# Interleaving two sequences' scatter columns with each other and the expert loads, and moving decay products into the expert steps

### Which function is being tuned?

```python
x = x + attn0(_layernorm(x))
# experts: N = 2048 tokens, E = 64, TOP_K = 8, C = 512
scores, idx = jax.lax.top_k(softmax(xn @ gate_w.T), TOP_K)
flat_e = idx.reshape(-1)
order = jnp.argsort(flat_e)
pos = jnp.arange(P) - starts[e_sorted]
xbuf = jnp.zeros((E, C, D)).at[e_sorted, pos].set(xn[tok_sorted], mode='drop')
y = silu(xbuf @ w_gate[e].T) * (xbuf @ w_up[e].T) @ w_down[e].T      # per expert
x = x + scatter_add(y_pair)
# layer 1 attention, per head h
diag_decay = jnp.where(idx >= 0, jnp.exp(-s * idx), 0.0)
qk = jnp.einsum('bhmd,bhnd->bhmn', qi, ki) * diag_decay
x = x + attn1(_layernorm(x))
x = x + ffn1(_layernorm(x))
```

### What does the change do?

Of the first of the two late sequences three columns instead of five are sent ahead of the last sequence's slots. Behind its first column, columns 1 and 2 of the last sequence are each followed by a row load (0 and 1), and from column 3 on each column is sent for both sequences, followed by one load. The warming matmuls go from 22 calls to 14 (two instructions each in the trace). The four decay products of D1 leave their place between the last sequence's routing and the experts; one stands at the end of the step of each of the experts 1 to 4. For that the second pair of experts is taken out of the loop.

```diff
             slots_known(pool, LATE[0])
-            for k in range(5):
+            for k in range(3):
                 scatter_column(pool, LATE[0], k)
             slots_known(pool, LATE[1])
...
             scatter_column(pool, LATE[1], 0)
-            scatter_column(pool, LATE[1], 1)
             early_sent(pool)
-            load_early(0)
-            load_early(1)
-            scatter_column(pool, LATE[1], 2)
-            scatter_column(pool, LATE[1], 3, range(1))
-            load_early(2)
-            scatter_column(pool, LATE[1], 3, range(1, TB))
-            scatter_column(pool, LATE[1], 4)
-            load_early(3)
-            for k in range(5, TOPK):
+            for k in range(1, 3):
+                scatter_column(pool, LATE[1], k)
+                load_early(k - 1)
+            for k in range(3, TOPK):
                 scatter_column(pool, LATE[0], k)
                 scatter_column(pool, LATE[1], k)
                 load_early(k - 1)
...
             early_sent(pe)
             column_sent(pe, 0)
-            keep_warm(bank[6], 22)
+            keep_warm(bank[6], 14)
             b_trans(0, 0)
...
                 turn(b, b < NB, b + 1 < NB, b > 0)
-            decay(D1, "decay1_exp", None, range(4))
...
                     b_down(e + 1, 1 - s)
+                    if isinstance(i, int) and i < 2:
+                        decay(D1, "decay1_exp", None, range(e - 1, e))
                     if isinstance(e, int) and e >= COMBINE_FROM:
                         d_combine(0, e - COMBINE_FROM)
...
             b_pair(0)
-            with dve.Fori(1, E // B2 - 3) as i:
+            b_pair(1)
+            with dve.Fori(2, E // B2 - 3) as i:
                 b_pair(i)
```

### Where does the old version spend its time?

The page is one execution under the profiler, slowest core; times in us unless marked ns, Lnnn a source line. Parts: engine busy times, 40 slices in busy tenths (PEclk is TensorE's granted clock), DMA queues, the critical chain, the costliest instruction groups (busy, mean ns, idle before and its releaser), DMA issues.

```text
span 1409.1 us, 28614 instructions
## 1 busy us (share of the span) xinstructions
PE 1299.1 (92%) x9260; PEld 1156.8 (82%) x9260; DVE 999.2 (71%) x2071; ACT 799.8 (57%) x1543; POOL 452.1 (32%) x490
## 2 busy tenths in 40 slices
PE   5888864999999998599999999999999999999998
PEld 4566643788888887489899899899999998998997
DVE  5688864777777776657677677676686676776655
ACT  4222313566666665346666666666666666666664
POOL 1076777310111012325324243261162253241110
PEclk9999986999999999799999999999999999999999
DMA  9994234899888988401000010010010010000000
GB/s 301 425 370 138 98 115 150 290 301 297 297 294 302 303 296 302 162 20 42 16 26 29 16 38 17 15 49 3 20 47 0 27 40 15 26 26 1 9 1 9
DMA packets 58383, 173.67 MB, mean 123 GB/s; under 512 B 10064, under 2 KB 26960, under 8 KB 56144
## 3 DMA queue, kind: packets, MB, share of 16 engines
q1 hardware_dynamic: 35952, 103.61, 20.7%
q0 software_dynamic: 21504, 67.13, 15.1%
q10 hardware_dynamic: 864, 2.12, 0.4%
HBM read 86.83 MB, written 85.98 MB: 123 GB/s over the span
## 4 chain that ended last, share of the span: by engine, by line
PE 61%; DMA 12%; issue 8%; DVE 7%; POOL 6%; ACT 4%; SPq 2%; another core or an unknown queue 0%; DVEq 0%; POOLq 0%; ACTq 0%
PE bank L850 18%; DMA experts<-in_moe_in 9%; PE bank L855 9%; PE bank L902 7%; PE bank L839 6%; POOL y_rows L436 5%; PE bank L885 4%; PE bank L875 4%; PE bank L943 3%; PE bank L886 2%; PE bank L876 2%; DVE experts L1575 1%; DVE experts L1562 1%; ACT experts_r L1027 1%; PE bank L768 1%
## 5 line engine op out<-in xcount | busy, mean ns | idle before, releaser
L850 PE MATMUL bank<-layer_r 128*128 128x256 f32 x2048 | 308.1, 288 | 9.4 <-issue 4.9
L1366 DVE TENSOR_TENSOR layer_r<-W,layer_r 128x1024 fp32r<-128x1024 f32 (+2 forms) x229 | 256.5, 1121 | 48.0 <-ACT layer_r L1185 48.0
L850 PEld LDWEIGHTS bank<-layer_r 128*128 128x128 f32 x2048 | 266.3, 191 | 14.1 <-issue 12.8
L1185 ACT ACTIVATE layer_r<-W 128x1024 fp32r<-128x1024 f32 (+2 forms) x226 | 221.7, 981 | 60.0 <-PE bank L902 37.2
L580 POOL TENSOR_TENSOR layer<-layer 128x256 f32<-128x256 f32 x120 | 87.4, 729 | 422.7 <-ACT layer L1260 422.2
L768 PE MATMUL bank<-experts_r 128*96 128x512 f32 x768 | 195.4, 404 | 2.8 <-DVE experts_r L1550 2.3
L550 POOL DMA_INDIRECT rows<-y_rows,sidx x128 | 169.3, 1322 | 56.5 <-issue 32.9
L855 PE MATMUL bank<-layer_r 128*128 128x256 f32 x1024 | 175.2, 283 | 0.0
L768 PEld LDWEIGHTS bank<-experts_r 128*96 128x96 f32 x768 | 122.1, 164 | 52.1 <-issue 6.1
L436 POOL DMA_INDIRECT y_rows<-W x128 | 129.0, 1008 | 62.6 <-issue 56.0
L855 PEld LDWEIGHTS bank<-layer_r 128*128 128x128 f32 x1024 | 145.6, 192 | 0.0
(11 more groups left out here) (143 smaller groups left out, 2283.2 us busy)
## 6 DMA issues: line engine op xcount, KB each, us to landing
y_rows<-D SPq DMA_DIRECT2D x32, 1024.0 KB, 39.2
experts<-y_rows POOLq DMA_DIRECT2D x64, 512.0 KB, 4.8
y_rows<-experts SPq DMA_DIRECT2D x64, 512.0 KB, 4.4
W<-in_w SPq DMA_DIRECT2D x32, 416.0 KB, 5.1
experts<-in_moe_in SPq DMA_DIRECT2D x64, 192.0 KB, 5.0
experts<-in_moe_down SPq DMA_DIRECT2D x64, 96.0 KB, 4.6
y_rows<-W POOLq DMA_INDIRECT x128, 2.4
rows<-y_rows,sidx POOLq DMA_INDIRECT x128, 3.3
```

What stands on the lines that cost most here:

```text
L850: pe.matmul(out, Whi1[s][:, c * step + at:c * step + at + P], x_[:, c, :], start=(n == 0 and c == 0 and x_ is hi), stop=False, skip_group_ ...
L1185: nc.scalar.activation(Whi1[i % 2][:, 0:W.shape[1]], W, ACT.Copy).then_inc(S["d_whi"], 1)
L1366: return nc.vector.tensor_tensor(dst, src, hi.bitcast(F32), ALU.subtract)
```

### How long did it take before?

| what | value |
|---|---|
| time, median of 3 runs | 1412.93 us (1412.92 to 1417.47) |
| the profiled execution's own time | 1411.06 us |
| its span | 1409.1 us |
| TensorE busy | 1299.1 us, 92% |
| VectorE busy | 999.2 us, 71% |
| ScalarE busy | 799.8 us, 57% |
| GpSimd busy | 452.1 us, 32% |
| mean granted TensorE clock | 0.973 |

### What did the forecast say?

GpSimd was taken to bound the kernel where the change acts. Of a 9 us head start, 5.3 us of holes less 0.7 us stays, about 4.6 us: 1408.3 us, 8 times in 10 between 1405.0 and 1412.2 us.

### What happened to the run time?

The edit hardly moved the run time (-0.27%).

| | before | after |
|---|---|---|
| median of 12 runs each | 1413.49 us (1410.37 to 1418.43) | 1410.37 us (1407.26 to 1415.95) |
| ratio, 95% interval | | 0.9973 (0.996 to 0.9986) |
| the profiled execution's span | 1409.1 us | 1405.3 us |
| TensorE busy | 1299.1 us | 1296.1 us |
| mean granted TensorE clock | 0.973 | 0.973 |

The kernel became faster by 0.27%, 3.8 us by the ratio and 3.1 us by the medians: within 0.5%, and clear of its own interval.

The account below looks back on a forecast made before the run.

Parts of the forecast that it names:

- step 2: From expert 2 on, GpSimd's stream decides; it gets shorter by 5.3 us of holes, less 0.7 us for the moved products.
- Step 1: Ahead of the experts, load 0 goes near 223.4 us and the first transposes near 228 us, 9 us early.
- Step 3: In the steps of experts 1 to 4 the decay products take 4.6 us of VectorE, which has idle time there.
- Step 4: Afterwards the expert loop paces itself, so the shift of about 4.6 us carries to the end.
- the forecast's way to the other side: Shorter warming and stalls ahead of experts 2 to 5 lower TensorE's clock, moved products hold up scatters and splits: 1415 us.

### Why the prediction held, and where it missed

The kernel was forecast at 1408.3 us, 4.6 us under the time before, by a head start of 9 us of which GpSimd's stream of scatters and row loads would leave 4.6. It took 1410.37 us, 3.1 us under the kernel before by the medians and 0.27% (0.14 to 0.4%) by the ratio. The time lay in the range, the side was right, and so was the outline: an early head start, most of it given back at the row loads, the rest kept to the end. By the medians the gain was a third smaller than forecast. In part that nearness was luck, as step 2 shows: the term that the forecast rested on came out at 1.09 us instead of 4.6.

In what follows the lead at an expert is how much sooner than before TensorE begins to transpose that expert's rows, counted in both kernels from the moment when the last sequence's slots become known (218 us), and an expert's step runs from its transposes to those of the next.

**The main cause.** The new order of scatters and loads, together with the shorter warming, made the kernel faster, and not the moved products: with order and warming changed and the decay products left in their old place, the ratio was 0.9983 (0.9968 to 0.9998); with the products moved alone it was 1.0013 (1.0001 to 1.0026). The order has an effect of its own: the kernel with the products moved and 22 warming calls took 1415.68 us in the old order and 1412.38 us in the new one, with a lead at the last expert of -0.92 and 1.19 us. The rest of the change's lead of 3.25 us there may be the cut of the warming to 14 calls, but the intervals with 14 and with 22 calls overlap, so its share stays open. The order sends only three columns ahead of the last sequence's slots, so expert 0's rows are asked for 5.64 us earlier (224.70 instead of 230.34 us) and TensorE takes them 7.94 us earlier. 3.0 us of it remain at expert 8, and 3.3 us at the last expert.

**Step 1, the head start of 9 us: right, 1 us too large.** Load 0, the row load of expert 0, was forecast at 223.4 us and went at 224.70. GpSimd had sent its three columns before the slots were known and stood idle for 0.90 us, and the first scatter of the last sequence took 1.57 us, beside VectorE's splits of weights. The warming took 4.81 us as forecast (4.9), and the transposes began at 229.19 us instead of near 228.

**Step 2, "GpSimd's stream decides, and gets shorter by 5.3 us, less 0.7 us for the moved products": this step failed, first in size.** The waits of 1.13 and 1.78 us ahead of loads 1 and 2 did vanish. But two moved products fell on scatters and stretched them from 0.97 us to 2.73 and 2.36 us, 3.15 us in place of the 0.7 us taken off. GpSimd's first scatter after the slots were known also began 0.57 us later than before (219.12 against 218.55 us), and took 0.60 us more than the forecast's 0.97. That leaves 4.6 - 2.45 - 0.57 - 0.60 = 1.0 us: the last load with scatters ahead of it, that of expert 6, went 1.09 us earlier. With the products moved behind the scatters the two slow scatters were gone, and that load went 3.04 us sooner still after the slots: the collision is real and has that size.

**Step 2 failed in kind, too.** TensorE's lead isn't the stream's: it was 3.0 us at expert 8, while the stream's end had gained 1.1. Between the issue of a load and its transposes lie also the transfer and the clock, and the forecast had a term for neither. The load of expert 4 was issued 2.48 us earlier than before (246.83 against 249.31 us) but took 6.1 us to land instead of 4.0, and expert 3 had left TensorE idle for 4.42 us. What expert by expert became of the lead can be added up from the starts of the transposes. Of 7.94 us at expert 0, 5.68 are left at expert 3; 1.9 of the 2.3 us went in the step to expert 2, 5.57 instead of 3.67 us, with a wait of 1.75 us for its rows. The step to expert 4 took 9.71 us instead of 5.08 (4.63 lost); the step to expert 5 7.58 instead of 7.88 (0.30 gained); the step to expert 6 5.08 instead of 6.73 (1.65 gained), since before it was this step that ran slow after the wait at expert 5. 5.68 - 4.63 + 0.30 + 1.65 = 3.0 us. In both kernels the long wait, which slows the next matmuls, is for a load that landed late, 6.8 us after its issue before and 6.1 after, where the load ahead of it took 4.0 and 3.9; the change moved this from expert 5 to expert 4 and made the wait longer. The products don't explain the late landing: with them left out altogether the load of expert 4 was issued 1.4 us sooner after the slots than in the change and took 7.1 us to land, and the wait was still 3.65 us. With the products moved behind the scatters it was issued 1.6 us sooner, took 5.1 us, and the wait was 1.72 us; but the next load took 7.5 us and brought a wait of 2.87 us at expert 5. The change's load of expert 4 falls into 10 us in which the core's DMA engines were busy for 0.93 and 0.98 of the time; before, these stretches had 0.58 and 0.80. That the crowd of transfers makes it late is argued from this; no run thinned the other transfers out.

**Step 3, that VectorE has room for the products in the steps of experts 1 to 4: right there, and for a narrower reason than given.** A step of VectorE with a product in it takes 5.78 us (262.44 to 268.22), against 5.08 us of TensorE, so each product uses up 0.7 us of what VectorE is ahead. Two of the four run before or in TensorE's wait of 4.42 us at expert 4. The other two run behind it, where TensorE waits for nothing: VectorE's split of the copied rows, behind which the next transposes stand, ended 0.84 and then 0.16 us before them (264.86 against 265.70, 270.62 against 270.78 us), and TensorE's steps stayed at 5.08 us. From expert 6 to expert 10 the lead stays at 2.9 to 3.0 us. Put into the steps of experts 9 to 12, four in a row with no wait for rows among them, the same products cost 3.2 us, TensorE's steps going from 5.08 to 5.78 us, and the ratio was 0.9987 (0.9973 to 1.0001) instead of 0.9973. The idle share of VectorE over the span told nothing of this.

**Step 4, that the shift carries to the end: right.** 2.97 us at expert 8, 3.25 us at the last expert, 3.8 us at the end of the span. It isn't exact: over experts 20 to 63 the lead of the kernel without products went from 4.18 to 3.31 us with nothing changed there.

**Of the forecast's way to the other side**, 1415 us by a lower clock and held-up scatters, both came and took part of the shift, but not all of it. The shorter warming wasn't to blame for the lower clock: behind it the transposes ran at 1.04 us, as they did before, and putting the 22 calls back gave a ratio of 0.9991 (0.9978 to 1.0005), not better.

### What carries over to other kernels?

Follow a head start past the first stage that can swallow it: a first item 7.9 us early was worth 3.0 us, because the next five were still handed out by a queue with four scatters ahead of each, and one of them took 6.1 us to land instead of 4.0. Forecast when a load lands, not only when it is issued. Before moving work into an "idle" engine, look at two things: what the engine that issues DMAs does at that moment, and whether that step of the loop has room in a row of such steps; the same 1.2 us products cost some 3 us of scatter time in one place, two of them nothing behind a long wait, and four in a row 3.2 us of TensorE time in another. When runs differ by a few microseconds of 1410, compare traces from the last point that the change can't touch, and not from the start.

### What did the runs show of the hardware?

- A GpSimd scatter (indirect DMA, 0.97 us on its own) was held up when it ran across a VectorE product of two SBUF tensors, 1.2 us long. In the stretch of the experts that happened eight times in three kernels (2.73, 2.36; 1.75, 1.97, 2.52; 1.90, 2.52, 2.36 us), and each time the scatter ended 0.85 to 0.87 us after the product did (246.84 against 245.99 us in the change). Without such a product in that stretch none lasted 1.4 us. The Trainium skill, "SBUF — State Buffer", section "Who interferes with whom", says that a VectorE instruction with two SBUF inputs contends with a GpSimd instruction that reads SBUF. The slow scatters agree with it. But not each scatter beside such an instruction is slow: in the kernel before, one of 0.97 us at 214.72 lies almost wholly beside a VectorE product of two SBUF tensors (L1467, from 214.87 to 216.09 us). Nor is it always the later of the two that is held up: five of the eight scatters had begun before the product (244.11 against 244.78 us in the change), and the products took 1.21 or 1.22 us in every case.
- After 4.42 us without work TensorE's transposes took 1.96 us instead of 1.04 and twelve products 4.70 us instead of 3.02, at a mean granted clock of 0.66 in 250 to 260 us: part of that stretch ran at the lower of its two levels, 1.2 instead of 2.4 GHz. After waits of 1.75 us the transposes took 1.09 us, after 2.65 us 1.72, after 2.87 us 1.96, and after 3.46 us 1.55.
- With the same 44 warming matmuls, the warming took 7.72 us in the kernel before, 6.98 us with the products moved alone and 6.50 us in the change with 22 calls.
- A row load of 512 KB landed between 3.7 and 7.6 us after its issue. The same load, expert 4's, took 4.0 us with the core's DMA engines busy for 0.58 and 0.80 of the time (245 to 255 us before the change) and 6.1 us with 0.93 and 0.98 (the same stretch after it).
